# Attention outputs normalised after a trip through device memory instead of two turns on TensorE

**Trace summary.** How to read it: one execution, slowest core, us unless ns; L and a number is a source line. 1 busy time by engine, 2 the same in 40 slices (tenths; PEclk the granted TensorE clock), 3 DMA queues, 4 the chain that set the end, 5 groups by cost and what they waited for, 6 DMA issues and landing times.

```text
span 3630.6 us, 72683 instructions
## 1 busy us (share of the span) xinstructions
PE 3442.2 (95%) x21955; PEld 1193.7 (33%) x21955; DVE 3020.3 (83%) x3541; ACT 2471.9 (68%) x4770; POOL 424.4 (12%) x393
## 2 busy tenths in 40 slices
PE   7999999979999999999999999999999999999997
PEld 4555555522322222222222222222223232323232
DVE  5555555589898989898989898989898999999994
ACT  2434433438786868786868686878787778777876
POOL 3444444400000000000000000000000000000000
PEclk9999999979999999999999999999999999999999
DMA  3222222311120202021212111121212121212110
GB/s 98 81 81 81 84 85 82 93 45 48 25 65 20 71 18 67 23 62 25 60 25 59 36 49 54 31 60 25 60 25 60 26 59 26 59 29 57 34 37 12
DMA packets 278518, 184.96 MB, mean 51 GB/s; under 512 B 114560, under 2 KB 271488, under 8 KB 278144
## 3 DMA queue, kind: packets, MB, share of 16 engines
q1 hardware_dynamic: 278144, 180.34, 18.2%
HBM read 120.46 MB, written 58.72 MB: 49 GB/s over the span
## 4 chain that ended last, share of the span: by engine, by line
PE 59%; DVE 10%; issue 7%; ACT 3%; ACTq 0%; DVEq 0%; DMA 0%; POOLq 0%; POOL 0%; SPq 0%
PE psum L859 25%; PE psum L847 17%; PE psum L123 10%; DVE minus_max L152 6%; PE psum L887 3%; PE psum L871 2%; ACT o_sum L947 2%; DVE o_norm L977 1%; DVE inv_sum L974 1%; PE psum L878 1%; DVE y_b L998 1%; ACT probs L956 1%; PE psum L130 1%; DVE o_norm_t L988 1%; ACTq L955 0%
## 5 line engine op out<-in xcount | busy, mean ns | idle before, releaser
L956 ACT ACTIVATE probs<-psum 128x512 f32<-128x512 f32 x4096 | 2137.4, 603 | 682.7 <-PE psum L847 680.0
L152 DVE TENSOR_REDUCE minus_max<-psum 128x1 f32<-128x1024 f32 x2048 | 2388.1, 1218 | 98.7 <-PE psum L123 80.4
L847 PE MATMUL psum<-q_stack,k_stack 50*128 50x512 f16 x4096 | 1183.3, 386 | 60.5 <-issue 40.2
L859 PE MATMUL psum<-probs,v_ones 128*32 128x512 f32 x8192 | 1104.3, 611 | 11.1 <-ACT o_sum L947 2.5
L123 PE MATMUL psum<-k_stack,q_stack 48*128 48x512 f16 x4096 | 1008.3, 390 | 81.0 <-DVE y_b L998 18.1
L847 PEld LDWEIGHTS psum<-q_stack,k_stack 50*128 50x128 f16 x4096 | 290.5, 94 | 1010.3 <-ACT probs L956 804.0
L1051 POOL TENSOR_TENSOR y_b<-y_b,x_b 128x1024 f32<-128x1024 f32 x32 | 75.5, 2358 | 2814.2 <-DVE y_b L998 2814.2
L123 PEld LDWEIGHTS psum<-k_stack,q_stack 48*128 48x128 f16 x4096 | 223.2, 94 | 522.7 <-DVE minus_max L152 310.1
L442 DVE SCALAR_TENSOR_TENSOR h_t<-psum,silu_gate 128x512 f32<-128x512 f32 x192 | 132.7, 691 | 225.2 <-ACT silu_gate L673 225.2
L564 PE MATMUL psum<-xn_high,w_half 128*128 128x512 f16 x768 | 293.0, 381 | 7.8 <-issue 7.8
L564 PE MATMUL psum<-xn_low,w_half 128*128 128x512 f16 x768 | 292.7, 381 | 0.0
(11 more groups left out here) (75 smaller groups left out, 1552.8 us busy)
## 6 DMA issues: line engine op xcount, KB each, us to landing
q_stack<-q_parts SPq DMA_DIRECT2D x768, 64.0 KB, 2.4
x_t<-x SPq DMA_DIRECT2D x32, 512.0 KB, 4.4
q_parts<-parts SPq DMA_DIRECT2D x64, 256.0 KB, 2.1
gate_rows<-gate_t SPq DMA_DIRECT2D x32, 512.0 KB, 3.1
x_b<-x SPq DMA_DIRECT2D x16, 1024.0 KB, 8.0
gate_b<-gate_rows SPq DMA_DIRECT2D x16, 1024.0 KB, 10.4
out<-y_b SPq DMA_DIRECT2D x15, 1024.0 KB, 5.6
k_stack<-k_parts SPq DMA_DIRECT2D x384, 32.0 KB, 2.2
```

What stands on the lines that cost most here:

```text
L152: self.nc.vector.tensor_reduce(self.minus_max[:, half, unit:unit + 1], self.psum[:, bank:bank + 2].rearrange("p a n -> p (a n)"), AX.X, AL ...
L847: pe.matmul(psum[:, n % S_BANKS], maxima.k_stack[rows, g, kt * P:(kt + 1) * P], maxima.q_stack[rows, g, half, HEAD_AT[j]], start=True, sto ...
L859: ins = pe.matmul(psum[32 * j:32 * j + 32, O_BANK], maxima.v_ones[:, g, kt], probs[:, kt % NR, HEAD_AT[j]], start=(kt == 0), stop=(kt == K ...
L956: nc.scalar.activation(probs[:, kt % NR, j], psum[:, (PER_GROUP * s + j) % S_BANKS], ACT.Exp, scale=SCORE_SCALE).then_inc(exp_done, 1)
```

**Starting point.**

| what | value |
|---|---|
| median of three runs (lowest to highest) | 3631.63 us (3631.42 to 3632.29) |
| profiled execution, own time | 3632.4 us |
| profiled execution, span | 3630.6 us |
| granted TensorE clock, mean | 0.985 |
| busy: TensorE, VectorE, ScalarE, GpSimd | 3442.2, 3020.3, 2471.9, 424.4 us |
| first scores' reductions L152 on VectorE, x2048 | 2388.1 us busy |
| outputs: transposes L871 (x492), reciprocal L974, product L977 (x123 each), from 900 us on | 80.7, 31.6, 52.2 us busy |
| norm: transposes L878 (x256), copy L988 (x32) | 35.0, 39.2 us busy |
| GpSimd's add of x, L1051, 128x1024 | 2358 ns each |
| landing of a transfer: q_parts, 256 KB; k_stack, 32 KB (medians) | 2.1 us; 2.2 us |
| transfers in all | 184.96 MB, 51 GB/s |

**Task.**

```python
xn = layernorm(x)
q, k, v = heads(xn @ Wq), groups(xn @ Wk), groups(xn @ Wv)
weights = softmax(q k^T * HEAD_DIM ** -0.5)      # over the keys, per head
s = concat_heads(weights v) @ Wo
g = silu(ffn(xn))
out = x + s * g
```

**Modification.** The outputs of a half step are no longer turned. ScalarE copies them into one of two buffers, and a transfer stores them in device memory, per batch and half as [head, 32 rows, 512 queries] (16 output rows, then the rows of sums). When four half steps of one half are stored, they are fetched back with all 16 heads' rows on 128 partitions, the layout that the projection takes. The sums are fetched apart as 128x64, inverted by VectorE in one instruction, stored, and fetched again with each head's row repeated for 16 partitions. GpSimd multiplies the two. The first half of a batch is fetched in its last half step, the second half in the first half step of the next batch; project0 moves to slot 6 of the first half step, project1 to slot 4 of the second. The diff, cut to its core:

```diff
     def turns(hs, kt, first, last):
         found = []
         if kt == 2 and not (last and hs == HALF_STEPS - 1):
             found.append("max")
-        if kt == 5 and not (first and hs == 0):
-            found.append("outputs")
-        if hs == 1 and not first:
-            found += {1: ["norm0"], 3: ["norm1"], 4: ["project0"], 6: ["project1"]}.get(kt, [])
-        if last and hs == HALF_STEPS - 1:
-            found += {6: ["norm0"], 7: ["project0"]}.get(kt, [])
+        if not first:
+            found += {(0, 6): ["project0"], (1, 4): ["project1"]}.get((hs, kt), [])
         return found
...
+            def send_outputs(b, hs):
+                g, half = hs // HALVES, hs % HALVES
+                sp.wait_ge(o_copied, HALF_STEPS * b + hs + 1 + copied0)
+                sp.dma_start(o_rows[b, half, g], o_sum[:, half]).then_inc(o_sent[half], 16)
+
+            def gather_outputs(b, half):
+                sp.wait_ge(o_sent[half], 16 * GROUPS * (b + 1) + o_sent0)
+                sp.wait_ge(norm_done, HALVES * b + half + 1 - HALVES + norm0)
+                sp.dma_start(sum_b[:, half], o_heads[b, half, :, HEAD_DIM].rearrange("h (q n) -> h q n", n=SUMS)
+                             ).then_inc(sum_in, 16)
+                for k in range(2):
+                    heads = slice(k * HEADS // 2, (k + 1) * HEADS // 2)
+                    sp.dma_start(o_b[:, half, k], o_heads[b, half, heads, 0:HEAD_DIM]).then_inc(o_in[half], 16)
+
+            def spread_inverses(b, half):
+                sp.wait_ge(inv_done, HALVES * b + half + 1)
+                sp.dma_start(inverse_rows[b, half], inv_b[:, half]).then_inc(inv_sent, 16)
+                sp.wait_ge(inv_sent, 16 * (HALVES * b + half + 1))
+                for k in range(2):
+                    heads = slice(k * HEADS // 2, (k + 1) * HEADS // 2)
+                    sp.dma_start(inv_wide[:, half, k],
+                                 inverses[b, half, heads].unsqueeze(1).to_broadcast([HEADS // 2, HEAD_DIM, BANK])
+                                 ).then_inc(inv_in[half], 16)
...
                         maxima.load_step(sp, b + (g > 0), (g + GROUPS - 1) % GROUPS)
                     for half in range(HALVES):
                         hs = HALVES * g + half
+                        if hs:
+                            send_outputs(b, hs - 1)
+                        elif not first:
+                            send_outputs(b - 1, HALF_STEPS - 1)
+                            gather_outputs(b - 1, 1)
+                        if hs == HALF_STEPS - 1:
+                            gather_outputs(b, 0)
                         if "max" in turns(hs, 2, first, last):
...
+                        if hs == HALF_STEPS - 1:
+                            spread_inverses(b, 0)
+                        if hs == 0 and not first:
+                            spread_inverses(b - 1, 1)
...
+            def invert_sums(b, half):
+                dve.wait_ge(sum_in, 16 * (HALVES * b + half + 1))
+                nc.vector.reciprocal(inv_b[:, half], sum_b[:, half]).then_inc(inv_done, 1)
...
+                    if kt == 5 and hs == HALF_STEPS - 1:
+                        invert_sums(b, 0)
+                    if kt == 5 and hs == 0 and not first:
+                        invert_sums(b - 1, 1)
...
+            def normalise(b, half):
+                pool.wait_ge(o_in[half], 2 * 16 * (b + 1))
+                pool.wait_ge(inv_in[half], 2 * 16 * (b + 1))
+                nc.gpsimd.tensor_tensor(o_norm_t[:, half], o_b[:, half], inv_wide[:, half], ALU.mult).then_inc(norm_done, 1)
```

More of the change, by code:

```diff
@@ L698, in _, with attend @@
             act.preload_act_table(ACT.Exp)
-def attend(nc, psum, ident, maxima, x, w_o, gate_in, out, batches):
+def attend(nc, psum, ident, maxima, x, w_o, gate_in, outputs, inverses, out, batches):
     tokens, dim = x.shape
@@ L724, in attend @@
     out_v = out.rearrange("(b t p) d -> b p t d", t=KT, p=P)
-    END = ("outputs", "norm1", "project1")
+    SUMS = HEADS * BANK // P
+    o_rows = outputs.rearrange("b h (g j) r n -> b h g (j r) n", g=GROUPS)
+    o_heads = outputs
+    inverse_rows = inverses.rearrange("b h j (q n) -> b h (j q) n", n=SUMS)
     def turns(hs, kt, first, last):
@@ L775, in attend @@
         probs = sb("probs", [P, NR, PER_GROUP, BANK])
[L776 to L779, removed]
+        o_sum = sb("o_sum", [P, 2, BANK])
+        sum_b = sb("sum_b", [P, HALVES, SUMS])
+        inv_b = sb("inv_b", [P, HALVES, SUMS])
+        o_b = sb("o_b", [P, HALVES, 2, BANK])
+        inv_wide = sb("inv_wide", [P, HALVES, 2, BANK])
+        o_norm_t = sb("o_norm_t", [P, HALVES, 2, BANK])
         x_b = sb("x_b", [P, KT, dim])
@@ L789, in attend @@
         o_copied = sem("o_copied")
-        o_turned = sem("o_turned")
+        o_sent = [sem("o_sent0"), sem("o_sent1")]
+        sum_in = sem("sum_in")
+        o_in = [sem("o_in0"), sem("o_in1")]
         inv_done = sem("inv_done")
-        norm_turned = sem("norm_turned")
+        inv_sent = sem("inv_sent")
+        inv_in = [sem("inv_in0"), sem("inv_in1")]
+        norm_done = sem("norm_done")
         y_done = sem("y_done")
@@ L795, in attend @@
         stored = sem("stored")
-        exp0, av0, copied0, turned0, summed0, stored0 = S_BANKS, NR, 1, 1, 1, 16
+        exp0, av0, copied0, summed0, stored0, norm0, o_sent0 = S_BANKS, NR, 1, 1, 16, 2, 16
         block = ctx.enter_context(nc.Block())
@@ L805, in _ @@
             sp.sem_inc(stored, stored0)
+            for half in range(HALVES):
+                sp.sem_inc(o_sent[half], o_sent0)
+            def send_outputs(b, hs):
[19 more added lines that the diff above has]
+                                 ).then_inc(inv_in[half], 16)
             def batch(b, first, last):
@@ L830, in _ @@
             batch(batches - 1, False, True)
+            send_outputs(batches - 1, HALF_STEPS - 1)
+            gather_outputs(batches - 1, 1)
+            spread_inverses(batches - 1, 1)
             for hq in range(2):
@@ L861, in weighted_values, with project @@
                 ins.then_inc(av_done, 1)
-            def turn(name, n_half, use, at, settled):
+            def project(b, hq, use, at, settled):
                 bank = ring_bank(at)
                 pe.wait_ge(maxima.ring_free, use - (0 if settled else 1) + ring0)
[L867 to L875, removed]
-                    for k in range(2):
[L877 to L890, removed]
+                pe.wait_ge(norm_done, HALVES * b + hq + 1 + norm0)
+                for t in range(QT):
+                    for k in range(2):
+                        ins = pe.matmul(psum[:, bank + t // 2, (t % 2) * dim:(t % 2 + 1) * dim],
+                                        o_norm_t[:, hq, k, t * P:(t + 1) * P], wo[:, k],
+                                        start=(k == 0), stop=(k == 1))
+                ins.then_inc(y_done, 1)
             def batch(b, first, last):
@@ L920, in batch @@
                                 else:
-                                    turn(name, n_half, base + at, at, not has_maxima(hs, last))
+                                    project(b - 1, int(name[-1]), base + at, at, not has_maxima(hs, last))
                                 at += 1
@@ L932, in _ @@
                 weighted_values(batches - 1, s - LAG)
-            for name in END:
-                turn(name, HALF_STEPS * batches, base + at, at, True)
+            for hq in range(2):
+                project(batches - 1, hq, base + at, at, True)
                 at += 1
@@ L940, in _, with copy_outputs @@
             act.sem_inc(o_copied, copied0)
[L941 to L947, removed]
+            def copy_outputs(b, hs):
+                g, half = hs // HALVES, hs % HALVES
+                act.wait_ge(av_done, SLOTS * b + KT * (hs + 1) + av0)
+                act.wait_ge(o_sent[half], 16 * (GROUPS * b + g) + o_sent0)
+                nc.scalar.copy(o_sum[:, half], psum[:, O_BANK]).then_inc(o_copied, 1)
             def batch(b, first):
@@ L957, in batch @@
                                              ACT.Exp, scale=SCORE_SCALE).then_inc(exp_done, 1)
-                        if kt == LAG - 1 and j == 2 and not (first and hs == 0):
-                            copy_outputs(HALF_STEPS * b + hs - 1)
+                        if kt == LAG - 1 and j == 2 and hs:
+                            copy_outputs(b, hs - 1)
+                        if kt == LAG - 1 and j == 2 and not hs and not first:
+                            copy_outputs(b - 1, HALF_STEPS - 1)
             batch(0, True)
@@ L963, in _ @@
                 batch(b, False)
-            copy_outputs(HALF_STEPS * batches - 1)
+            copy_outputs(batches - 1, HALF_STEPS - 1)
         @block.vector
         def _(dve):
[L968 to L989, removed]
+            def invert_sums(b, half):
+                dve.wait_ge(sum_in, 16 * (HALVES * b + half + 1))
+                nc.vector.reciprocal(inv_b[:, half], sum_b[:, half]).then_inc(inv_done, 1)
             def gate(b, hq, at):
```

(36 more changed lines are left out.)

**Forecast.** The prediction took VectorE and TensorE as tied where the change acts. From 3631.6 us it took 130 us for turns and added 9 (reciprocals), 22 (wait) and 6 (end): 3538.6 us, predicted as 3538 us, range 3503 to 3585 us.

**Outcome.** Change in run time: -2.4%.

The changed kernel takes 3545.16 us (median of four runs, 3533.27 to 3549.53), the kernel before 3631.96 us on the same chip. The ratio is 0.9755, with a 95% interval of 0.9732 to 0.9779: 2.4% faster. The runs of the changed kernel differ by 16 us, those of the kernel before, beside them, by less than 2 us and in the later comparisons by up to 8 us; the trace shown here is that of the fastest run, with a span of 3531.5 us.

The account below looks back on a forecast made before the run.

Parts of the forecast that it names:

- The main cause: In the half steps, the outputs turn on TensorE and VectorE goes: 0.66 us each, 127 in the stream, 84 us gained.
- The turns of the divided outputs: In the half step with two norm turns and one projection: both turns go, 3.1 us together, 15 times, 46 us.
- The wait for the sums: First half step: VectorE waits about 5 us for store and gather, mostly beside the projection; charged 1.5 us a batch, 22 us.
- The reciprocals: On VectorE, two reciprocals a batch are added to the path, about 0.3 us each, 9 us in all.
- The end: Four transfers follow each other ahead of the last product: about 11 us, less 5 us of turns gone, net 6 us.
- The way to end slower: Wait for the sums not covered (6 us more, 15 times) and maxima about 1 us late in 62 half steps: 3690 us.

Follow-up runs that it names:

- the slower run: The changed kernel once more, with no edit: median 3546.41 us (3538.61 to 3550.77); the traced run has a span of 3547.7 us.

**Why the prediction was right.**

The forecast was 3538 us with a range of 3503 to 3585 us; measured were 3545 us, against 3632 us before. The gain comes from turns that leave TensorE and VectorE: of the 99 us by which the traces differ, 55 us are gained in the plain half steps and 56 us in the first two half steps of each batch, and some 12 us are lost again at the end and elsewhere. Point by point:

- **The main cause: the turns leave, on TensorE and on VectorE.** The forecast took 0.66 us for each turn of a half step's outputs, from the distance of the weighted values around it, and said that the two engines are tied. The plain half step fell from 20.26 to 19.58 us, 0.68 us, in 81 places of the trace. With the four transposes of each half step put back alone, and next to nothing of the division, a half step took 20.20 us and the kernel 3615.14 us; with VectorE's division put back alone it took 19.90 us and the kernel 3582.37 us. So each engine's part costs time when it is there alone, 0.62 and 0.32 us, and both together cost hardly more than TensorE's, the larger: both parts had to go for the whole 0.68 us. Price and mechanism were right.
- **The turns of the divided outputs.** Both together were taken as 3.1 us a batch, and the projections as staying at 4.2 us each. The first and second half step of a batch, which held them, went from 51.98 to 48.23 us together. The second, with one projection, is 4.19 us longer than a plain half step, as the forecast had it, so these turns are gone from the path, 46 us in all; no run put them back alone. The first is 4.88 us longer than a plain one, so 0.7 us came back there, where the wait for the sums and a reciprocal now stand.
- **The wait for the sums.** VectorE's wait was put at 5 us, with 1.5 us of it charged, because the projection just behind keeps VectorE idle for 3.16 us anyway, and 0.3 us was charged for the reciprocal. In the loop VectorE waits 3.0 to 3.9 us, TensorE works on meanwhile, and the 0.7 us of the first half step are all that wait and reciprocal can have cost. That the wait hides beside the projection was right; its charge was too large by 1.1 us a batch, 17 us in all. With the inversion moved so that it no longer waits, the kernel took 3542.47 us beside 3546.41 us, a ratio to the kernel before of 0.9761 against 0.9763, so the wait isn't paid in full. That run can't price the rest: TensorE then waited 0.68 us a batch at the end of the first half step, for the row maxima or for ScalarE.
- **The reciprocals.** 0.3 us each was taken; an instruction of 128x64 takes 0.54 us. That is VectorE's time and not the path's: where one was moved into the second half step without a wait, that half step took 0.14 us more. The term was not too small.
- **The end.** Net 6 us was taken. From the last output copy to the end it takes 30.5 us instead of 15.4 us, and the last half step gives back 5.3 us, so 9.7 us net. Two things were left out: the spread of the inverses over the partitions takes 6.3 us from its issue to the product, and TensorE, idle for 13.9 us, does its last projection in 5.80 us at a mean granted clock of 0.63, instead of 3.72 us. The Trainium skill gives, in "DMA: Bandwidth & Descriptors" (Anatomy of one DMA — SWDGE (gpsimd) path), a fixed part of about 2.0 us for each transfer that GpSimd issues. Here SyncE issues them, and the trace has the same order: the fetch of sums, 32 KB, lands in 2.2 us and the store of outputs, 256 KB, in 2.2 us too.
- **The term that was missing: the turn-round of the loop.** The sum let this half step gain like any other, to 24.36 us (24.72 us less 0.66 us for the turn, plus 0.3 us for a reciprocal). It took 24.86 us in the fastest run and 25.79 us in a slower one, so 7 and 19 us more over the 13 turn-rounds in the loop. TensorE's pause there is 3.09 us in the kernel before, 3.74 and 4.25 us in the two runs, and the granted clock falls to 1.2 GHz behind it. The 0.93 us between the two runs make 12 of the 16 us by which they differ. With the spread that falls on the turn-round cut from 512 KB to 4 KB the pause was still 3.61 us and the half step 24.99 us, so this traffic isn't shown to be the cause, though the kernel's median was 10 us lower, at 3535.78 us; the cause is open.

That the total came so close is in part luck. By place, the first two half steps of a batch gained 17 us more than the forecast in the fastest run and 13 us more in the slower one; the turn-rounds took 7 and 19 us more and the end 4 us more, which nearly cancels it.

The way to end slower, by which the wait is uncovered and the maxima land late in every half step, didn't come about: TensorE waited for the maxima once in the loop, for 0.2 us. But in a batch's first half step they have little to spare: with the inversion moved, TensorE got there earlier and waited for them up to 1.2 us.

**What to carry to other kernels.**

Where two engines are busy to the same per cent, put back the part of each alone: here TensorE's part brought back 0.62 us of 0.68 us and VectorE's 0.32 us, so removing only one of them would have left much of the price. A wait that arises on one engine can be free when it lies beside work for which that engine had to wait anyway; compare the idle time before both instructions, and when a run without the wait is no faster, look for the wait that took its place. The end of a kernel shows each transfer in full length, and a loop's turn-round, which a sum over half steps treats like any other place, has to be read from the trace by itself.

**What the runs showed of the hardware.**

The pause of TensorE at the turn-round of a loop isn't a constant: 2.9 to 3.4 us in the kernel before, with only instruction traffic; 3.4 to 4.1 us in one run of the changed kernel and 3.7 to 5.1 us in another, with 512 KB of transfers issued at the same time; 3.4 to 3.8 us with the same transfers and TensorE's transposes put back; 3.4 to 3.9 us with those transfers cut to 4 KB. The transfers in one such pause of the changed kernel, by queue (packets, MB, share of 16 engines over 4 us):

```profile
q1 hardware_dynamic: 234, 0.45, 28.9%
q8 instruction: 2, 0.03, 3.6%
q14 instruction: 1, 0.01, 0.5%
```

The instructions' packets run beside 0.45 MB of the kernel's own. The Trainium skill says in "Runtime: NRT & Kernel Launch" (Instruction fetch mechanics) that a taken branch to a target outside the two pages of instructions at hand forces a transfer of the target page before execution goes on. The trace agrees in that the instruction queues are active in the pause and TensorE shows no other wait; that the kernel's own transfers delay this one is not shown, since the pause was still 3.61 us with them cut, against 3.74 us and 4.25 us.

Behind each of the 13 pauses at the turn-round the granted clock fell to its lower level, in the kernel before as in the changed one. In two of the 13 first half steps of the slower run, and in one of the fastest, it fell a second time, just behind the projection and a long wait of VectorE for the sums: in the fastest run VectorE waited 3.90 us, TensorE then stood idle for 0.81 and 0.73 us, and the half step took 26.1 us instead of some 24.3 us. With the inversion moved so that VectorE didn't wait, no first half step took more than 24.9 us.
